# Narrow cross attention: the values mixed for groups of two or three key tiles

## The edit

Mixes are no longer done one tile at a time, two tiles behind. They are done in groups: tiles 0 and 1 after the scores of tile 3, 2 and 3 after those of tile 5, and so on to 8 and 9 after tile 11; tiles 10, 11 and 12 after tile 1 of the next quad. There is a buffer of probabilities for each of the 13 tiles (`KT` is 13). The copy of the finished mix, its transposes (`turn`), and one step of the rows of shifts (`rows_at`, `copy_lower`) come one tile later.

```diff
-LAG = 2
 SCORE_RING = 2
-PROBS_RING = 4
+PROBS_RING = KT
+
+MIXED_AT = {3: (0, 1), 5: (2, 3), 7: (4, 5), 9: (6, 7), 11: (8, 9)}
+MIXED_NEXT = (10, 11, 12)
...
-                    if t >= LAG:
-                        mix_tile(n, j, t - LAG)
-                    elif not (isinstance(b, int) and n == 0):
-                        mix_tile(n - 1, (j - 1) % QUADS, KT - LAG + t)
-                    if t == 2 and not (isinstance(b, int) and n == 0):
+                    if t == 1 and not (isinstance(b, int) and n == 0):
+                        for old in MIXED_NEXT:
+                            mix_tile(n - 1, (j - 1) % QUADS, old)
+                    if t == 3 and not (isinstance(b, int) and n == 0):
                         turn(n - 1)
-                    if t == 4 and not is_last(b, j, 1):
+                    for ready in MIXED_AT.get(t, ()):
+                        mix_tile(n, j, ready)
+                    if t == 5 and not is_last(b, j, 1):
                         wait(pe, mix_divided, n)
                         rows_at(2 * n + 2, 0)
...
-            for t in range(KT - LAG, KT):
+            for t in MIXED_NEXT:
                 mix_tile(QN - 1, QUADS - 1, t)
...
-                    if t == 1 and not (isinstance(b, int) and n == 0):
+                    if t == 2 and not (isinstance(b, int) and n == 0):
                         copy_mix(n - 1)
-                    if t == 5 and not is_last(b, j, 1):
+                    if t == 6 and not is_last(b, j, 1):
                         copy_lower(2 * n + 2, (j + 1) % QUADS, 0)
```

## What the kernel has to compute

```python
D_MODEL, NUM_HEADS = 128, 16
D_K = D_MODEL // NUM_HEADS
qh = split_heads(q @ w_q + b_q)          # (8, 16, 256, 8)
kh = split_heads(k @ w_k + b_k)          # (8, 16, 1601, 8)
vh = split_heads(v @ w_v + b_v)
scores = jnp.einsum('bhsd,bhtd->bhst', qh, kh) / np.sqrt(dk).astype(jnp.float32)
dists = jax.nn.softmax(scores, axis=-1)
attn = jnp.einsum('bhst,bhtd->bhsd', dists, vh)
return attn.reshape(B, -1, D_MODEL) @ w_0 + b_0
```

## Where the time went without the edit

| What | Value |
|---|---|
| Time, median of 3 runs | 3751.53 us (3750.23 to 3761.74) |
| Span of the profiled execution (its own time) | 3754.0 us |
| Steady part of the narrow heads, 320 to 920 us: TensorE busy | 600.00 of 600 us, granted clock 1.00 |
| the same, VectorE busy | 519.63 us |
| the same, ScalarE busy | 458.90 us |
| Mixes (L1230) in the whole span | 257.3 us busy |

### Its profile

One profiled execution on the slowest core, in us unless ns is written; L12 is line 12 of the kernel. 1 busy time (PEld: TensorE's weight loads), 2 busy tenths in 40 slices (PEclk: granted clock), 3 DMA queues, 4 the chain that ended last, 5 costly groups with the idle time before them and its releaser, 6 DMA issues. The chain is left out here.

```text
span 3754.0 us, 56616 instructions
## 1 busy us (share of the span) xinstructions
PE 3296.0 (88%) x18140; PEld 2124.1 (57%) x18140; DVE 2139.7 (57%) x3815; ACT 1843.3 (49%) x3711; POOL 253.1 (7%) x260
## 2 busy tenths in 40 slices
PE   3359999999278778865999999999999999999996
PEld 2132333333145435534677777777777777777774
DVE  3568888887156656653445555555455455455454
ACT  2225777777156646633344444444444444444442
POOL 0030000000033223300000000000000000000000
PEclk7688999999678988896999999999999999999998
DMA  3052211211400000001000000000000000000000
GB/s 84 20 196 53 53 45 48 51 45 28 39 1 1 6 15 1 0 6 26 18 0 5 5 0 9 0 0 9 0 9 0 0 9 0 9 0 0 0 0 13
DMA packets 148950, 75.51 MB, mean 20 GB/s; under 512 B 101026, under 2 KB 139580, under 8 KB 148860
## 3 DMA queue, kind: packets, MB, share of 16 engines
q1 hardware_dynamic: 148860, 74.36, 7.8%
HBM read 52.77 MB, written 21.17 MB: 20 GB/s over the span
## 5 line engine op out<-in xcount | busy, mean ns | idle before, releaser
L704 PE MATMUL banks<-L_xattn_heads_pT,L_xattn_heads_context 128*128 128x256 f32 (+1 forms) x3328 | 823.2, 379 | 0.0
L678 PE MATMUL banks<-contextT,L_xattn_heads_qT 128*128 (+2 forms) x2048 | 740.4, 504 | 4.5 <-ACT L_xattn_heads_probs L777 2.3
L770 ACT ACTIVATE L_xattn_heads_pT<-banks 128x512 f32<-128x512 f32 x512 | 305.1, 596 | 749.1 <-PE banks L691 749.0
L704 PEld LDWEIGHTS banks<-L_xattn_heads_pT,L_xattn_heads_context 128*128 128x128 f32 (+1 forms) x3328 | 593.2, 190 | 59.6
L1346 DVE TENSOR_REDUCE L_xattn_heads_peaks<-banks 128x1 f32<-128x802 f32 x512 | 502.2, 989 | 78.5 <-PE banks L1216 70.9
L1324 ACT ACTIVATE L_xattn_heads_probsT<-banks 128x512 f32<-128x512 f32 (+1 forms) x832 | 458.0, 595 | 144.0 <-PE banks L1254 142.2
L678 PEld LDWEIGHTS banks<-contextT,L_xattn_heads_qT 128*128 128x128 f32 x2048 | 369.0, 190 | 267.5 <-issue 28.4
L813 DVE TENSOR_REDUCE L_xattn_heads_peak<-banks 128x1 f32<-128x802 f32 x256 | 254.2, 993 | 442.7 <-PE banks L678 442.7
L691 PE MATMUL banks<-ident,L_xattn_heads_probs 128*128 128x128 f32 (+1 forms) x3328 | 488.7, 273 | 2.0 <-ACT L_xattn_heads_pT L770 0.9
L691 PEld LDWEIGHTS banks<-ident,L_xattn_heads_probs 128*128 128x128 f32 (+1 forms) x3328 | 401.9, 140 | 123.0 <-issue 51.2
L764 DVE COPY L_xattn_heads_pT<-banks 128x512 f32<-128x512 f32 (+1 forms) x512 | 250.0, 488 | 299.5 <-PE banks L691 299.5
(11 more groups left out here) (360 smaller groups left out, 3498.5 us busy)
## 6 DMA issues: line engine op xcount, KB each, us to landing
L_xattn_keys<-L_xattn_kv_parts SPq DMA_DIRECT2D x24, 400.2 KB, 3.8
L_xattn_kstack<-L_xattn_keys SPq DMA_DIRECT2D x64, 150.1 KB
L_xattn_values<-L_xattn_kv_values SPq DMA_DIRECT2D x8, 936.0 KB, 4.4
L_xattn_values<-L_xattn_values SPq DMA_DIRECT2D x32, 234.0 KB
L_xattn_kstack<-L_xattn_keys SPq DMA_DIRECT2D x64, 100.1 KB
context_raw<-in_ctx_dram SPq DMA_DIRECT2D x8, 768.0 KB
L_xattn_heads_context<-in_ctx_dram SPq DMA_DIRECT2D x8, 768.0 KB
L_xattn_kstack<-L_xattn_keys SPq DMA_DIRECT2D x64, 50.0 KB
```

Of the source, the lines that this page charges most:

```text
L678: ins = pe.matmul(score[:, bank, 0:width], qT[k][:, q * P:(q + 1) * P], g.ctxT[:, b, bank * QUARTER:bank * QUARTER + width], start=True, s ...
L704: ins = pe.matmul(mix, kv[slot][0:rows, t, :], pT[k][0:rows, t, :], start=(t == 0), stop=(t == KT - 1))
L770: return act.activation(o, i, ACT.Copy)
```

## Expected

Not TensorE alone but waits for score banks (ScalarE) and VectorE would bound the grouped kernel: 1.3 us per quad, some 40 us over 32 quads, taken as 35, giving 3786 us, range 3745 to 3808.

## On the chip

New time over old: 1.0098, so slower.

The kernel after takes 3793.76 us (median of 4 runs, 3789.11 to 3795.64) against 3751.29 us before; the ratio is 1.0098 with a 95% interval of 1.008 to 1.0115. That is about 1% slower, 37 us by the ratio (30 to 43 us by its interval), 42 us by the medians. The profiled execution's span is 3793.9 us against 3754.0 us. All of it lies in the changed stage: the exponentials of the narrow heads start from 311.7 to 947.9 us before and from 311.7 to 988.9 us after, 41.0 us more. What follows does not change (2805.4 us from the last mix's weight load to the end before, 2804.3 us after).

The account below looks back on a forecast made before the run.

Parts of the forecast that it names:

- TensorE as the only limit before: Narrow cross attention: TensorE reads as busy throughout before the change, a steady key tile taking 1.43 us.
- a saving of about 0.2 us for each change to the mix and back that goes: Narrow heads: seven of 13 changes go in each of 32 quads, 45 us if TensorE were the only limit.
- the forecast 2.65 us: TensorE's own work per pair of tiles in the narrow heads, claimed to fall from 2.86 us to 2.65 us.
- a tile without a mix wait for its score bank: Scores 1.18 us apart, the second released by ScalarE's exponential; a pair becomes 3.04 us, 0.18 us more than before.
- the next chunk wait about 0.35 us for VectorE: After second chunks in tiles 2, 6 and 10: one reduction takes 0.99 us; net about +0.2 us each.
- tiles 12, 0 and 1 with their three mixes: The group of three mixes across two quads: claimed 4.63 us against 4.29 us, 0.34 us more per quad.
- sum of 40 us: Loss of 1.3 us per quad (2 x 0.18 + 3 x 0.2 + 0.34) over 32 quads; 35 us taken.
- The rival of the forecast: Waits for score bank and VectorE mostly overlap with slack elsewhere in the quad, giving 3715 us; faster given 0.14.

## Review

### Why the prediction was right

The forecast was 3786 us, slower; 3793.76 us was measured, 37 us more than the kernel before by the ratio. The main cause of the loss: the grouped order makes TensorE wait for ScalarE (44 us) and for VectorE (37 us), and these waits are worth more than the 43 us that the grouping saves.

- The forecast began with TensorE as the only limit before, and with a saving of about 0.2 us for each change to the mix and back that goes, seven in each of 32 quads: 45 us. Right. With exponentials of 64 columns instead of 512 and reductions of 401 columns instead of 802, so short that they hardly hold TensorE back, the grouped kernel took 3712.26 us and the kernel before 3756.08 us: 43 us by their ratios. The kernel before gained almost nothing from the shorter work (ratio 0.9986). In the grouped kernel with the shorter work a pair of tiles took the forecast 2.65 us.
- The forecast had a tile without a mix wait for its score bank, so that a pair takes 3.04 us. Right: 3.01 us, with 1.15 us from the first tile's start to the second's. A score product, its exponential and the release of one of two banks form a loop of about 1.15 us, and nearly all of a short tile is ScalarE's own time: its two exponentials take 1.12 us back to back, where TensorE has 0.79 us of work. Before, the mix filled that loop in each tile; now two mixes fall in one tile and none in the next. With exponentials of 64 columns alone the kernel after lost 44 us (ratio 0.998 instead of 1.0098), so that wait alone ate the saving.
- After tiles 2, 6 and 10 the forecast had the next chunk wait about 0.35 us for VectorE. Right in kind, a little small: 0.37 to 0.45 us in the trace. Three chunks now come so close together that a reduction of 0.99 us is not done when its half of PSUM is wanted again. With reductions of 401 columns alone, 0.57 us, the kernel after lost 37 us (ratio 0.9999).
- For tiles 12, 0 and 1 with their three mixes the forecast had 4.63 us (its own rows add up to 4.65) against 4.29 us. Right in kind, a little large: 4.55 us (608.06 to 612.61 us).
- Of its sum of 40 us the forecast took 35, since waits can overlap. The reason did not hold: taking away both waits gave 85 us, about the sum of 37 and 44 us for each alone. The runs cannot tell 35 from 40 us, as their own interval is 30 to 43 us. The trace gives 41.0 us for the stage, but not as the sum had it, 1.3 us in each of 32 quads: in the steady part a quad lost 1.19 us, and the last two, in which the chunks run out and which the forecast counted like the others, 4.4 us; another 2 us fell into the first quad, which partly ran at a lower granted clock after. That these made up for each other is luck.
- The rival of the forecast was that the waits overlap with slack and the saving stays, 3715 us. There was no slack for them. The time is reached, 3712 us, only when both waits are taken away.

The balance by ratios: 43 us saved, about 37 us lost to VectorE and 44 us to ScalarE; a net loss of 38 us, against 0.98% or 37 us measured. Each of the terms is sure to some 8 us only, so that they meet within 1 us is chance. Neither the buffers nor the moved steps have a part in it: with the mixes single again, thirteen buffers kept, and the copy of the mix in its old place, the ratio was 1.0003.

The profile's figures of busy time could have misled here: before the change VectorE was busy 87% and ScalarE 76% of the stretch, which looks like room for a faster TensorE. There was room on average; there was none within a pair of tiles, as only two score banks and two halves for the chunks carry work from one tile to the next.

The Trainium skill, "TensorEngine Tiling (Array Packing)", section "Key Properties", says that a change of the tiling mode drains TensorE. The trace fits it: a mix starts 0.31 us after a score where a chunk starts 0.22 us after it, and the runs give the price, 43 us for 7 x 32 pairs of changes, 0.19 us a pair. But the products change from bf16 to f32 at the same place, and no run here tells the two apart.

### What to carry to other kernels

When work of one engine is put into groups, write down for each neighbour how long it takes from handing over a buffer to getting it back, and compare that with the shortest stretch between two uses in the new order, not with the mean: here 1.15 us against 0.79 us for the score bank, though the mean of a tile was 1.43 us. What the group saved came back as waits, because the buffers that link the engines (two score banks for groups of two tiles with two scores each, two chunk halves) could not carry the work over. The thirteen buffers of probabilities were at another link. More buffers in PSUM at the strained links would be the remedy to try; no run here tried it. To see whether such a wait is real, shorten the neighbour's work in both kernels: a wait that stays on the books with a neighbour that is long done is not a wait for it. In the kernel before, with exponentials of 0.22 us, the profile still booked 116 us as weight loads that wait for ScalarE, and TensorE was busy throughout.

### What the runs showed of the hardware that was not expected

The price of a change from wide products (bf16, full width) to products in four strips of 32 columns (f32) and back could be taken beforehand from two durations in a trace, one mix 0.62 us and three in a row 1.49 us: estimated at 0.2 us a pair of changes, measured at 0.19 us (0.15 to 0.23 us by the intervals of the two runs). The profile has no line for it. At each such change the weight loads show a gap of some 0.4 us, often with ScalarE named as its releaser, also when the exponential had long been done; the gap is longer than the price. The granted clock stayed at 1.00 in the stretch from 320 to 920 us although TensorE stood still for 7% of it.
